# Signed-graph attention: four blocks of row quads 1 and 2 scored by TensorE and Sign, a reordered first stage, three x buffers and a shorter verdict

## What was changed

Blocks 15, 14, 13 and 24 are no longer scored by VectorE. Each is loaded as kind "m", transposed, turned into its sign straight from PSUM by ScalarE and multiplied by the three u columns only; it is loaded again later for its product. There are 64 steps S in place of 72 and 44 steps P in place of 38. Loads and products come in another order, pieces of row quad 0 are sorted by half, scored columns 6 and 7 get a kind of their own ("d"). The normalization and the projections of the first stage are reordered, with group 7 normalized by GpSimd. x for the outputs is loaded into three buffers in place of two, the output transposes wait for the product's posting alone, and the verdict is five operations ahead of the last output in place of ten behind it.

```diff
-SLOTS, EVACUATED, AHEAD = 8, 4, 2
+SLOTS, EVACUATED, AHEAD, OUTS = 8, 4, 2, 3
 LOADS = """
-s241:0 k00:1 b02:2 b03:3 s141:4 k01:5 s042:6 s041:7 s040:2 s043:3 l10:6 s143:7 k11:2 s142:3 s242:6
...
+s040:0 k00:1 k01:2 s042:3 d022:4 d020:5 s041:6 s043:7 m15:4 l10:5 m14:0 d162:3 m13:6 k11:1 k12:7
+l20:5 d160:3 l21:0 m24:4 d262:6 b25:5 k23:3 l30:0 k22:4 d360:6 d260:5 l31:2 l32:1 d362:0 l41:2 k34:5
...
 PRODUCTS = """
-10 00 01 21 20 11 30 31 32 22 12 40 41 42 43 33 23 51 50 52 54 34 44 53 61 60 65 55 72 45 70 73 74
...
+00 10 14 15 13 20 21 24 01 11 30 31 32 22 12 41 40 42 43 33 23 53 50 51 54 44 52 34 60 61 55 63 65
...
 VECTOR_ORDER = """
-SSSSSSSS SSSSSSSS ELSGLSLS PLLSLSSS SSSSSSSE SSGLSSSP LLSLSLSL PSLSPLLS LSELSGLS LSPLLSLP SLSPLLSL
...
+SSSSSSSS SSSSSSSS ELLGSLSL PSSSSSSL PELGLSLS SSSLPLSL SPLLSLPS LSELLSGS LSLSPLLS LPSLSPLL SLSLSELS
...
-G_BEFORE_CHUNK = (1, 6, 17, 29, 39, 51, 75, 81)
+G_BEFORE_CHUNK = (2, 12, 25, 36, 47, 57, 79, 91)
...
-        NORM_POOL = (1, 3, 6)
+        NORM_POOL = (1, 3, 6, 7)
...
# load_x_again and store
-                s = output.number % 2
+                s = output.number % OUTS
-                if 2 <= output.number + 1 < QUADS:
-                    load_x_again(outputs[output.number + 1])
+                if output.number + OUTS - 1 < QUADS:
+                    load_x_again(outputs[output.number + OUTS - 1])
...
# ScalarE
+                    if stage.kind == SCORED_STAGE:
+                        nc.scalar.activation(mask[:, s, :], ps[:, pair:pair + 2, :].rearrange("p b n -> p (b n)"),
+                                             ACT.Sign).then_inc(act_masked, 1)
+                        continue
...
# TensorE: transpose, multiply
-                    pe.wait_ge(evacuated, stage.n - 1)
+                    before = stages[stage.n - 2]
+                    if before.kind == SCORED_STAGE:
+                        pe.wait_ge(act_masked, before.chunk + 1)
+                    else:
+                        pe.wait_ge(evacuated, before.passed + 1)
                 if stage.kind == OUTPUT_STAGE:
-                    pe.wait_ge(group_posted, stage.group.n + 1)
+                    pe.wait_ge(product_posted, stage.group.n + 1)
...
+                if stage.kind == CHUNK_STAGE:
+                    # the six product matmuls, as before
...
+                if stage.kind == SCORED_STAGE:
+                    used = U_COLS
...
# TensorE, first stage (ScalarE's copies likewise)
             transpose_xn(1)
+            widen_u(1)
             transpose_xn(2)
-            widen_u(1)
             transpose_xn(3)
             widen_u(2)
+            widen_u(3)
             project(0)
+            project(1)
             transpose_xn(4)
-            widen_u(3)
-            project(1)
             transpose_xn(5)
...
# VectorE
+            def judge():
+                Z_all, positive = Z[:, :], sums[:, :, ONE_COL]
+                link(nc.vector.tensor_scalar(check[:, 0, :], Z_all, Z_LOW, None, ALU.is_ge))
+                link(nc.vector.scalar_tensor_tensor(check[:, 1, :], Z_all, Z_HIGH, check[:, 0, :], ALU.is_le, ALU.mult))
+                link(nc.vector.scalar_tensor_tensor(check[:, 2, :], positive, 0.0, check[:, 1, :], ALU.is_gt, ALU.is_gt))
+                link(nc.vector.scalar_tensor_tensor(check[:, 3, :], positive, 0.0, check[:, 2, :], ALU.is_ge, ALU.is_le))
+                nc.vector.tensor_reduce(verdict[:, 0:1], check[:, 3, :], AX.X, ALU.max).then_inc(row_bad, 1)
...
                 elif step == "O":
-                    finish(next(next_stage))
+                    output = next(next_stage)
+                    if output.number == QUADS - 1:
+                        judge()
+                    finish(output)
```

More of the change, by code:

```diff
@@ L66 @@
 F_COLS, ONE_COL, F_ONE_COLS, U_COLS, N_COLS = slice(0, 3), 3, slice(0, 4), slice(4, 7), 7
-CHUNK_STAGE, OUTPUT_STAGE = "chunk", "output"
+CHUNK_STAGE, SCORED_STAGE, OUTPUT_STAGE = "chunk", "scored", "output"
 LOADS = """
-s241:0 k00:1 b02:2 b03:3 s141:4 k01:5 s042:6 s041:7 s040:2 s043:3 l10:6 s143:7 k11:2 s142:3 s242:6
-s140:4 k12:1 s243:5 b13:7 l20:3 l21:4 l30:7 k22:0 l32:4 l31:6 s240:3 s360:5 k23:2 k34:7 s460:3 l52:6
-s362:4 l40:5 l41:0 l42:1 b35:5 k33:4 l43:0 k44:5 l51:1 k45:0 l50:3 l54:4 s462:2 l65:1 k56:3 l53:2
@@ L124, in __init__ @@
         self.load, self.half = load, half
-        if load.kind != "s":
+        if load.kind in "kb":
             self.tiles, self.start, self.width = (2 * half, 2 * half + 1), load.column, 1
-        elif load.column == 6:
-            self.tiles, self.start, self.width = (load.tile + half,), 6, 2
+        elif load.kind == "d":
+            self.tiles, self.start, self.width = (load.tile + half,), load.column, 2
         else:
@@ L154, in schedule @@
         load.use = load.before.use + 1 if load.before else 0
-    pieces = [Piece(load, half) for load in loads if load.kind != "l" for half in range(2)]
-    pieces.sort(key=lambda p: (p.load.row, p.load.n, p.half))
+    pieces = [Piece(load, half) for load in loads if load.kind not in "lm" for half in range(2)]
+    pieces.sort(key=lambda p: (p.load.row, (1, p.half) if p.load.row == 0 and p.load.kind == "s" else (0, 0),
+                               p.load.n, p.half))
     starts = [sorted({p.start for p in pieces if p.load.row == q}) for q in range(quads)]
@@ L165, in schedule @@
     block_of = {(load.row, load.column): load for load in loads if load.kind in "kl"}
+    scored_of = {(load.row, load.column): load for load in loads if load.kind == "m"}
     groups, chunks = [], []
@@ L169, in schedule @@
         row, column = int(text[0]), int(text[1])
-        if not groups or (groups[-1].row, groups[-1].lower) != (row, column < row):
-            groups.append(Group(len(groups), row, column < row))
+        load = scored_of.pop((row, column), None) or block_of[row, column]
+        lower = column < row or load.kind == "m"
+        if not groups or (groups[-1].row, groups[-1].lower) != (row, lower):
+            groups.append(Group(len(groups), row, lower))
         for half in range(2):
-            stage = Stage(None, CHUNK_STAGE)
+            stage = Stage(None, SCORED_STAGE if load.kind == "m" else CHUNK_STAGE)
             stage.chunk, stage.group, stage.row, stage.column, stage.half = len(chunks), groups[-1], row, column, half
-            stage.load = block_of[row, column]
+            stage.load = load
             groups[-1].chunks.append(stage)
@@ L191, in schedule @@
             stages.append(chunk)
+    product = passed = 0
     for n, stage in enumerate(stages):
-        stage.n = n
-        if stage.kind == CHUNK_STAGE:
+        stage.n, stage.product, stage.passed = n, product, passed
+        product += stage.kind == CHUNK_STAGE
+        passed += stage.kind != SCORED_STAGE
+        if stage.kind != OUTPUT_STAGE:
             stage.load.last_stage = n
+    for group in groups:
+        products = [stage for stage in group.chunks if stage.kind == CHUNK_STAGE]
+        group.first_product, group.last_product = products[0], products[-1]
     return loads, pieces, starts, groups, chunks, stages
@@ L285, in main_path @@
         check = sb("check", [P, 4, T])
-        least = sb("least", [P, T])
-        verdict = sb("verdict", [P, 4])
+        verdict = sb("verdict", [P, 2])
         xn = product_T[:, :].rearrange("p (t f) -> p t f", f=F)
@@ L326, in main_path @@
         multiplied = sem("multiplied")
+        product_posted = sem("product_posted")
         group_posted = sem("group_posted")
@@ L339, in main_path @@
         all_bad = sem("all_bad")
-        x_again = [sem(f"x_again{s}") for s in range(2)]
-        stored = [sem(f"stored{s}") for s in range(2)]
-        NORM_POOL = (1, 3, 6)
+        x_again = [sem(f"x_again{s}") for s in range(OUTS)]
+        stored = [sem(f"stored{s}") for s in range(OUTS)]
+        NORM_POOL = (1, 3, 6, 7)
         FREE_QUAD = 1
@@ L408, in _ @@
                 if load.n == X_AGAIN_AFTER:
-                    load_x_again(outputs[0])
-                    load_x_again(outputs[1])
+                    for output in outputs[0:OUTS - 1]:
+                        load_x_again(output)
             for output in stores:
                 store(output)
-            for s in range(2):
-                sp.wait_ge(stored[s], 16 * (QUADS // 2))
+            for s in range(OUTS):
+                sp.wait_ge(stored[s], 16 * len(outputs[s::OUTS]))
         @block.gpsimd
@@ L481, in _ @@
             pool.wait_ge(row_bad, 1)
-            nc.gpsimd.partition_all_reduce(verdict[:, 3:4], verdict[:, 2:3], P, bass.bass_isa.ReduceOp.max)\
+            nc.gpsimd.partition_all_reduce(verdict[:, 1:2], verdict[:, 0:1], P, bass.bass_isa.ReduceOp.max)\
                 .then_inc(all_bad, 1)
@@ L491, in _, with normalize @@
             nc.scalar.activation(warm[:, 1:2], warm[:, 0:1], ACT.Sqrt).then_inc(warm_ready, 1)
-            def normalize(g):
+            def normalize(g, tiles=range(GRP)):
```

(58 more changed lines are left out.)

55 lines of the change are left out of this document (22 added, 33 removed).

## The program it belongs to

```python
h = relu(layernorm(x))                       # x: 4096 x 128
hw = h @ W                                   # 4096 x 128
pos, neg = (adj > 0), (adj < 0)              # adj: 4096 x 4096, 64 MB; here >= 0 and sparse
e_plus  = leaky_relu((pos@hw) @ a1 + (neg@hw) @ a2)     # one score for each row
e_minus = leaky_relu((neg@hw) @ a1 + (pos@hw) @ a2)
scores = where(adj > 0, e_plus[None, :], -9e15); scores = where(adj < 0, e_minus[None, :], scores)
out = x + (softmax(scores, axis=1) * adj) @ hw
```

## Baseline

| | |
|---|---|
| median of 3 runs | 410.93 us (410.63 to 412.87) |
| the profiled execution | 410.82 us, span 409.0 us |
| TensorE (PE) busy | 358.4 us, 88% of the span |
| VectorE (DVE) busy | 306.5 us, 75% |
| ScalarE (ACT) busy | 300.6 us, 73% |
| moved by DMA | 96.00 MB, mean 235 GB/s |
| posting a group's product (L791) | 683 ns each, 30 times |
| longest wait of TensorE | 12.9 us, once, before transposes (L659) for a load |

### One profiled run, no edit

How to read it: one execution, slowest core, us unless ns; L and a number is a source line. 1 busy time by engine, 2 the same in 40 slices (tenths; PEclk the granted TensorE clock), 3 DMA queues, 4 the chain that set the end, 5 groups by cost and what they waited for, 6 DMA issues and landing times.

```text
span 409.0 us, 7992 instructions
## 1 busy us (share of the span) xinstructions
PE 358.4 (88%) x2966; PEld 289.3 (71%) x2966; DVE 306.5 (75%) x617; ACT 300.6 (73%) x357; POOL 47.9 (12%) x90
## 2 busy tenths in 40 slices
PE   0486882299999999999999999999999999999991
PEld 0253772178878878888888888888888878788870
DVE  4849689989999999999756754776666565666674
ACT  1477672358878888988988888989786969696950
POOL 0820360310120030300200000211000000000000
PEclk9989887589999999999999999999999999999996
DMA  8996987889988988988666666666576867810103
GB/s 223 407 401 221 353 302 265 301 276 347 319 262 267 359 273 272 321 271 278 207 207 207 207 205 208 208 208 209 182 255 205 254 209 253 252 37 20 35 1 103
DMA packets 80309, 96.00 MB, mean 235 GB/s; under 512 B 3344, under 2 KB 65936, under 8 KB 80272
## 3 DMA queue, kind: packets, MB, share of 16 engines
q1 hardware_dynamic: 79840, 95.43, 70.4%
q10 hardware_dynamic: 432, 0.07, 0.1%
HBM read 93.39 MB, written 2.10 MB: 233 GB/s over the span
## 4 chain that ended last, share of the span: by engine, by line
PE 51%; issue 39%; ACT 4%; DVE 3%; POOL 2%; POOLq 0%; DVEq 0%
PE ps L676 25%; PE ps L659 17%; PE ps L689 4%; PE ps L610 2%; PE ps L600 2%; DVE selected L766 2%; ACT product_T L496 1%; ACT high L564 1%; POOL f_parts L465 1%; PE ps L593 1%; ACT hT L507 1%; POOL cols L472 1%; POOL f_rest L468 1%; ACT u_wide L511 1%; ACT L552 0%
## 5 line engine op out<-in xcount | busy, mean ns | idle before, releaser
L775 DVE TENSOR_TENSOR low<-ps,high 128x1024 fp32r<-128x1024 f32 x128 | 156.3, 1222 | 67.8 <-ACT high L564 65.2
L564 ACT ACTIVATE high<-ps 128x1024 fp32r<-128x1024 f32 x128 | 131.0, 1024 | 55.7 <-PE ps L659 55.6
L659 PE MATMUL ps<-ident,slots 128*128 128x128 f32 x1024 | 137.9, 279 | 14.6 <-DMA slots<-in_adj 12.9
L567 ACT ACTIVATE mask<-high 128x1024 int8<-128x1024 f32 x128 | 135.4, 1058 | 4.1
L659 PEld LDWEIGHTS ps<-ident,slots 128*128 128x128 f32 x1024 | 111.0, 141 | 15.2 <-issue 13.0
L676 PE MATMUL ps<-high,G_high 128*128 128x512 f32 x256 | 112.1, 438 | 3.9 <-DVE G_low L830 3.9
L676 PE MATMUL ps<-low,G_high 128*128 128x512 f32 x256 | 102.0, 399 | 0.0
L676 PE MATMUL ps<-high,G_low 128*128 128x512 f32 x256 | 101.8, 398 | 0.0
L766 DVE SCALAR_TENSOR_TENSOR selected<-slots,u_wide 128x512 bf16<-128x512 f32 (+1 forms) x112 | 91.7, 861 | 7.5 <-issue 6.8
L689 PEld LDWEIGHTS ps<-cols,mask 128*128 128x128 fp8e4 x1024 | 34.1, 96 | 37.2 <-issue 34.5
L676 PEld LDWEIGHTS ps<-low,G_high 128*128 128x128 f32 x256 | 48.4, 189 | 11.2
(11 more groups left out here) (84 smaller groups left out, 161.8 us busy)
## 6 DMA issues: line engine op xcount, KB each, us to landing
slots<-in_adj SPq DMA_DIRECT2D x170, 512.0 KB, 5.1
product_T<-in_x SPq DMA_DIRECT2D x4, 512.0 KB, 6.6
x_out<-in_x SPq DMA_DIRECT2D x8, 256.0 KB, 5.6
out<-x_out SPq DMA_DIRECT2D x8, 256.0 KB, 3.1
W_aug<-in_L_gnn_W ACTq DMA_DIRECT2D x1, 64.0 KB, 2.8
a_sb<-in_L_gnn_a ACTq DMA_DIRECT2D x2, 0.5 KB, 4.8
```

The source lines that it names most:

```text
L564: nc.scalar.activation(high[:, s, :], ps[:, pair:pair + 2, :].rearrange("p b n -> p (b n)"), ACT.Copy).then_inc(first_read, 1)
L567: nc.scalar.activation(mask[:, s, :], high[:, s, :].bitcast(FP32), ACT.Sign).then_inc(act_masked, 1)
L659: tr = nc.tensor.transpose(ps[:, pair + j, to:to + P], chunk_block(stage, j, k), ident[:, :])
L775: nc.vector.tensor_tensor(low[:, s, :], ps[:, pair:pair + 2, :].rearrange("p b n -> p (b n)"), high[:, s, :].bitcast(FP32), ALU.subtract). ...
```

## Expected

TensorE was taken to bound the steady part, starving before about 85 us behind VectorE's scoring. Of 10.3 us on TensorE's account VectorE lets some 8 through; 8 + 1.7 turns 410.9 into about 401.3 us, range 396.5 to 406.5.

## Measured

The kernel now needs 1.4% less time.

| | before | changed |
|---|---|---|
| median | 410.78 us (410.39 to 412.87, 4 runs) | 405.69 us (403.96 to 407.58, 4 runs) |
| ratio | | 0.9864, 95% interval 0.9825 to 0.9903 |
| profiled execution / span | 410.82 / 409.0 us | 405.56 / 403.8 us |
| TensorE busy | 358.4 us | 366.4 us |
| VectorE busy | 306.5 us | 297.2 us |

The kernel is 1.4% faster, 5.1 us by the medians and 5.2 us by the spans. The last product stage came 6.5 us earlier, but the end behind it grew by 1.3 us.

A forecast was written before the change was run, and what follows sets the result against it.

The forecast's parts named there:

- when the second G comes: Row quad 1's scoring on VectorE: first product needing the second G starts at about 74 us, not 81.5, 7.5 us earlier.
- 7.5 + 5.0 - 2.2 = 10.3 us on TensorE's account: TensorE's early products: 7.5 us from earlier G, 5.0 from block 20 in idle time, less 2.2 for two scored stages.
- VectorE lets some 8 us through: VectorE, 28.40 of 30 us busy from 100 to 130 us, loses only 5.1 us, so some 8 us arrive.
- A third buffer for x: Last output: x loaded earlier takes about 1.8 us off its 2.60 us wait, and the verdict moves into that wait.
- The strongest way to the other side: Scored blocks load late, G no earlier than 81 us, products starve between 85 and 160 us: about 414 us; slower: 0.05.

The follow-up runs named there:

- the old order: The changed kernel with loads, products, VectorE's order and the sorting of pieces put back, so no scored blocks: 410.59 us, ratio 0.9960 to the kernel before.

## Afterwards

### Why the prediction came out nearly right, and which of its steps failed

The forecast was 401.3 us in a range of 396.5 to 406.5 us; the kernel took 405.69 us, 0.9864 of the time before. Direction and range held, but the gain was 5.1 us where 9.6 us were forecast, and the time lay near the upper end of the range. Several steps of the working failed.

**The main cause of the gain: VectorE no longer scores three blocks of row quad 1, and TensorE fills its idle time.** A product stage is half a block's product on TensorE. Before, the fifth of them started 16.6 us later than TensorE alone would have had it (starts of the fourth and fifth at 62.4 and 81.5 us, less 2.5 us for the stage). TensorE waited there 12.91 us for the load of block 21, whose slot still held data that VectorE had to score, and then 2.43 us for the second G, the weights of row quad 1. Afterwards the stretch from 60 to 70 us is filled, 10.00 us busy of 10. From the fourth to the tenth product stage the kernel before took 33.0 us and the changed one 26.9 us, 6.1 us less. With the loads, products and VectorE's order put back together, the way from the first to the last product stage was 344.3 us, against 344.2 us before and 338.8 us with the change. How much of this comes from the moved scoring and how much from the new order of loads and products was not separated. Block 20 ahead of block 01, with the scoring left on VectorE, would also have filled idle time, and was not tried.

**Near in its number, wrong in its cause: when the second G comes.** The step said that six pieces and one subtraction less on VectorE, and one posting more, start the first product that needs the second G at about 74 us, 7.5 us earlier (its own terms add up to 8.1). The second G came at 75.2 us, 5.5 us earlier, 1.05 us of which lies ahead of the first product; the product that needs it started only at 78.1 us, 3.3 us earlier. Between the first and the second G VectorE was busy 26.4 us before and 17.0 us after, 9.4 us less, more than the step had. But it stood idle for 6.8 us there in place of 1.8 us, 3.3 us of it because TensorE was still at the scored stages. With these cut to an eighth on TensorE and ScalarE, the second G came 19.4 us after the start of the first product stage in place of 22.9 us. So the step left out that G also waits for the scored stages on TensorE, and it was partly luck that the number came near.

**Wrong: what that brings (the step "7.5 + 5.0 - 2.2 = 10.3 us on TensorE's account").** It counted the earlier G and the block pulled ahead as two gains, and gave six scored stages (the moved scoring on TensorE, half a block each) a place in idle time for nothing. All three draw on the same 16.6 us. What one can gain there is the idle time less the added work: 16.6 - 8 x 1.11 = 7.7 us. Two bubbles, short idle stretches at a hand-over, take away about 1.4 us each, where a product stage follows on a scored one and TensorE's transposes wait for ScalarE's copy (1.03 us) and VectorE's subtraction (1.24 us) in turn. The granted clock gives back 1.3 us: before, it was 0.50 when the fifth product stage came, and the stage took 3.8 us in place of 2.5 us. That is 6.2 us, and 6.1 us was measured from the fourth to the tenth stage. The first three stages took 1.0 us longer than before, at a low clock that differs from run to run (8.8 to 10.1 us in four profiles of this order), and 0.4 us was gained behind the tenth, so that 5.5 us is left from the first product stage to the last.

**Wrong: who limits (the step "VectorE lets some 8 us through").** In the changed kernel it is TensorE. With the scored stages cut to an eighth on TensorE and ScalarE, the way from first to last product stage shrank by only 2 to 2.6 us although 7.8 us of TensorE work were gone, for VectorE was then busy 15.00 of 15 us from 70 to 85 us, and one load was waited for 2.2 us. The two are balanced to about 2 us, TensorE in front. That way was then 8.1 us shorter than before the change, so the 8 us were about what VectorE and the loads allow, but they weren't the limit that acted. The working had it from 5.1 us less for VectorE to do; its busy time fell by 9.3 us.

**Right in size, but given back: the end.** A third buffer for x was to take 1.8 us off the wait of the last output. It began 4.2 us after the last product stage in place of 5.9 us: 1.7 us. With two buffers, the later start of the output transposes and the old verdict put back, the output began 6.1 us after it and the kernel took 408.35 us. The shorter verdict as such gives nothing: from the output's start to TensorE's branch it was 4.91 us with the long verdict and 4.86 us with the short one.

**Not foreseen: 3.0 us for an instruction fetch at the very end.** TensorE, ScalarE, VectorE and SyncE each end by branching over a fallback path that is not executed. TensorE's branch took 3.34 us where it had taken 0.35 us, and a 16 KB instruction fetch on queue 8 began only 0.9 us after the branch had, with a second one 3.1 us behind it. With the code that is jumped over cut short, and nothing that is executed changed, the branch took 0.35 us and the kernel 403.03 us. With redundant waits put into TensorE's idle start (31 more instructions in the trace), and the whole jump left as it is, the fetch began 5.5 us ahead of the branch, the branch took 0.46 us and the kernel 402.20 us (ratio to the kernel before 0.9765, interval 0.9724 to 0.9807, clear of the changed kernel's 0.9825 to 0.9903). So the place of the branch in the stream decided; that the added instructions of the scored stages had moved it to a bad one is the likely reading, as with the old order, which has none of them, the same long jump took 0.23 us. That agrees with the Trainium skill, "Runtime: NRT & Kernel Launch", section "Instruction fetch mechanics": instructions are streamed in blocks of 16 KiB, the next while the current one runs, and a taken branch whose target is outside the window of two blocks waits for the fetch. This trace agrees in the size of the fetch (16,384 bytes) and in its coming after the branch. The blocks' boundaries themselves are not in the trace, so that the window holds two of them was not shown.

**Not costed: the first stage.** The prediction gave the reordered first stage no time. In the profiles the first product stage came 1.05 us earlier. With the old first stage put back alone the kernel took 409.69 us, 4.0 us more (1.9 us by the ratios to the kernel before, whose intervals overlap; 4.4 us, the branch taken off, against the kernel with the redundant waits, which was measured on the same chip). The first product stage came 3.1 us later. VectorE waited 3.87 us in place of 0.69 us for the transpose that turns the first maximum, which stands behind all projections on TensorE in the old first stage.

The sum by the spans, then: first product stage 1.05 us earlier, 5.5 us less up to the last one, 1.7 us less up to the branch, 3.0 us more in it: 5.2 us, the measured 409.0 - 403.8 us.

The strongest way to the other side was that the blocks to be scored are loaded late, that TensorE's scored stages end after VectorE's scoring, that G comes no earlier than 81 us, and that the time is about 414 us. One part of it came true: VectorE's scoring was over at 67.4 us, and the sums of the scored stages were posted at 72.4 us. G still came at 75.2 us, and TensorE waited for a load only once between 45 and 170 us, 0.9 us.

### What to carry to other kernels

When work is moved into an engine's idle time, take the idle time of that stretch once as a budget: idle minus added work minus the hand-over bubbles bounds the gain, and an earlier release of what the engine waited for cannot be added to it. Ask also whether the engine that was waited for now waits for the moved work: here VectorE did, and the second G came later than VectorE's own work asked for. When a kernel's instruction stream grows or shrinks and a long branch stands at its end, look at that branch and at the instruction fetches behind it before the result is put down to the schedule; a few harmless instructions in an idle stretch moved it by 3 us here. A change of order in one stage can be worth next to nothing alone and 2 to 4 us together with another, so undo parts from the changed kernel as well as adding them to the old one.

### What the runs showed of the hardware

TensorE's branch over the fallback took 0.23 to 0.46 us where the last fetch on queue 8 had gone out 5.3 us or more before it, or the target lay close, and 2.7 to 3.7 us in the four kernels where a fetch began together with the branch or up to 1.0 us after it. The branches of the other engines at the same place took 0.05 to 0.07 us in the kernels before and after. The Trainium skill, "Advanced Engine Details and Errata", section "Control Flow Timing", gives about 108 ns for a compare-and-branch; no such branch here took just that, and here the measured 50 to 460 ns count, and microseconds where the code has still to be fetched.

TensorE's granted clock was 0.52 from 70 to 85 us before, nearly all of it at the lower of its two levels (1.2 and 2.4 GHz), after it had been busy 4.18 of the 10 us ahead, and 1.00 with the same stretch filled. The changed kernel still has a slow stretch at the first products: 0.66 in the window from 50 to 60 us. There a product matmul took 0.63 us that took 0.40 us at 391 us, and the first product stage was 4.6 us long. In the kernel before, which has such a stretch there too, it was 4.0 us.

A scored stage (eight transposes, one Sign of 128 x 1024 from PSUM, eight mask matmuls) takes 1.11 us in a row of its kind.
